# A graph-attention layer and a mixture of eight experts on eight cores: one load on another queue, W1 in four transfers, two rows spread by TensorE, and new engine orders

## The chip, the cores and the metric

The kernel runs on the 8 cores of one Trainium2 chip. Every core works on 16 of the 128 graphs and holds all weights. No core waits for another. The metric is the device time of one execution in microseconds (us), which the slowest core sets. The five engines of a core are named as in the profile: PE is TensorE (PEld is its weight load), ACT is ScalarE, DVE is VectorE, POOL is GpSimd, SP is SyncE. SP and ACT can both start DMA transfers, each on a queue of its own.

## The reference

x and adj have the shape (128, 128, 128): 128 graphs, 128 nodes, 128 features or 128 neighbours. What is computed:

```
h  = layernorm(x);  Wh = h @ W
e  = leaky_relu(s1[:, :, None] + s2[:, None, :])       # s1 = Wh @ a1, s2 = Wh @ a2
P  = softmax(where(adj > 0, e, -9e15), axis=2)
x1 = x + gelu(layernorm(P @ Wh) * gnn_gamma + gnn_beta)
y  = layernorm(layernorm(x1)) * ffn_gamma + ffn_beta   # layernorm of the block, then that of the FFN
w  = softmax over the two largest of y @ Wr + br       # two experts of eight, others 0
out = x1 + sum over e of w[e] * (gelu(y @ W1[e] + b1[e]) @ W2[e] + b2[e])
```

Everything is float32. The outer layernorms have no gain; gamma and beta of the graph layer multiply along the feature axis, which lies along the free axis of a tile here.

## The kernel before, in words

**Blocks.** The 16 graphs of a core go through in five blocks of 2, 3, 4, 4 and 3 graphs (`BLOCKS`). A tile has the 128 nodes or features on the partitions and up to four graphs side by side. Blocks 0 and 1 are the early ones (`EARLY_BLOCKS`): they compute the values `x_norm @ [W, W a1, W a2]` first and mix afterwards. Blocks 2 to 4 get the node scores from POOL and DVE and mix ahead of the projection.

**Stages of a block**, by the names that the order tables use: `norm_stats` (statistics on DVE L539, the inverse root on POOL L364), `normalise` (DVE L562), `node_scores` (for the early blocks a transpose of x_norm on PE and a copy x_normT on ACT L478), `values` (PE L863, then DVE copies the node terms out, L625, and ACT the values, L483), `mask` (DVE L605 turns adj into 0 or a large negative number), `scores` (PE spreads a column, L826, DVE adds, takes leaky relu and the row maximum, L638 to L646), `softmax` (ACT L491), `probT` (PE transposes, ACT copies, L501), `project` (PE L908, DVE statistics of h and gain, POOL scale), `affine` (DVE L676, ACT gelu L511, POOL or DVE add), `ffn_stats`, `ffn_norm` (DVE L562, PE transposes, ACT xn_hi and xn L521 and L523, POOL xn_lo), `logits`, `gates`, `gatesT`, `bias_term`.

**Experts.** `up.b.e` is the first product of block b and expert e: for each half of the 256 hidden units three matmuls (L816, L817, L822), because y and W1 are both split into a high and a low part and three of the four products are kept. Three PSUM banks (`hid_bank`) take the halves in turn, and ACT empties each with a gelu (L455). `down.b.e` is the second product (L784, in float32, so each matmul counts twice in the trace) into one of two banks (`y_bank`), and DVE adds it to the result with the gate as its factor (L556). W1_hi is a rounding of W1 made by ACT (L465, four instructions, `split_W1_hi`), and W1_lo is the rest, made by DVE (L282, `split_W1_lo`); `up.0.e` needs the part that holds expert e.

**Order.** No scheduler runs. For each engine a table `PROGRAM` names the stages in the order in which the engine runs them, and semaphores hold a stage until what it reads is there. `warm.0` on PE is a matmul of the identity with itself into a bank that nobody reads. `turn_rows.0` makes a spread copy of W a and turns the rows of b1. An engine never skips a stage that waits.

**Loads.** SP starts x0, x1, adj1, the whole of W1, gamma and beta of the graph layer (each repeated over 128 partitions by the DMA), the small rows, W2 and then the blocks 2 to 4. ACT starts W, a and adj0.

## Time and profile before

| what | us |
|---|---|
| median of 3 runs | 152.75 |
| lowest and highest | 152.47, 153.37 |
| profiled execution, device time | 153.46 |
| its slowest core (core 0), first to last instruction | 151.4 |
| its fastest cores (1 and 3) | 148.5 |
| PE busy in core 0 | 134.6 (89%) |
| DVE, ACT, POOL busy in core 0 | 105.5, 82.1, 42.1 |

Busy time says how much an engine had to do, not that it set the end. The profile gives the span of each core, from its first to its last instruction; the device time of the same execution is 2.06 us longer than the longest span. PE is busy nine tenths or more of nearly every slice after the first quarter of the span, and it has gaps only at the start. The granted clock of TensorE is 1.000 on core 0 and between 0.966 and 1.000 on the others.

### The profile page before, as it was taken

How to read it: one execution, taken by the hardware profiler on the slowest of the kernel's cores; microseconds unless marked ns; L12 is line 12 of the kernel's file. 1: busy time of each engine (PE TensorE's matmuls, PEld its weight loads, DVE VectorE, ACT ScalarE, POOL GpSimd, SP SyncE). 2: the span in 40 equal slices, each digit the busy share in tenths (PEclk: the TensorE clock that was granted, in tenths of full speed). 3: DMA queues.
4: the chain of work that ended last, by engine and by line, in shares of the span. 5: the costliest groups of instructions: out<-in, count | busy, mean ns of one | idle time of the engine just before them, and what ended most of it. 6: DMA issues, size and time to landing. Idle time of an engine off the chain costs nothing.

```text
span 151.4 us, 2930 instructions; the slowest of 8 cores (148.5 to 151.4 us)
## 1 busy us (share of the span) xinstructions
PE 134.6 (89%) x932; PEld 125.2 (83%) x932; DVE 105.5 (70%) x462; ACT 82.1 (54%) x160; POOL 42.1 (28%) x74
## 2 busy tenths in 40 slices
PE   0633848999999999999999999999999999999992
PEld 0321737999999999999899989989888999999991
DVE  0517898849998989899859959697571786326053
ACT  3003934778487954579644299573656340641900
POOL 5202233725732384326151432122320400000000
PEclk9999999999999999999999999999999999999999
DMA  4673993000000100000010000000020000020001
GB/s 117 178 155 92 274 271 98 0 0 0 6 0 2 40 1 0 0 0 4 0 54 4 0 0 0 0 6 2 0 69 0 4 0 0 0 74 0 0 0 52
DMA packets 9152, 5.70 MB, mean 38 GB/s; under 512 B 929, under 2 KB 8626, under 8 KB 9138
## 3 DMA queue, kind: packets, MB, share of 16 engines
q1 hardware_dynamic: 8720, 5.33, 13.1%
q10 hardware_dynamic: 418, 0.20, 0.5%
q8 instruction: 7, 0.11, 0.3%
q14 instruction: 7, 0.06, 0.1%
HBM read 4.47 MB, written 1.05 MB: 36 GB/s over the span
## 4 chain that ended last, share of the span: by engine, by line
PE 83%; DMA 6%; DVE 5%; POOL 2%; issue 1%; ACT 1%; ACTq 1%; DVEq 0%
PE y_bank L784 37%; PE hid_bank L816 10%; PE hid_bank L817 10%; PE hid_bank L822 10%; DMA adj_in<-adj_dram 6%; PE bank_b L908 3%; PE bank_a L920 2%; PE hid_bank L833 2%; PE bank_b L826 2%; PE bank_c L895 2%; PE bank_a L826 2%; DVE acc L556 1%; PE bank_c L826 1%; POOL rstd_f L364 1%; PE bank_a L934 1%
## 5 line engine op out<-in xcount | busy, mean ns | idle before, releaser
L784 PE MATMUL y_bank<-W_sb,hid 128*128 128x128 f32 x504 | 60.6, 276 | 0.1
L784 PEld LDWEIGHTS y_bank<-W_sb,hid 128*128 128x128 f32 x504 | 59.2, 192 | 0.9 <-issue 0.3
L455 ACT ACTIVATE hid<-hid_bank,b_sb 128x384 f32<-128x384 f32 (+2 forms) x80 | 44.8, 601 | 27.2 <-PE hid_bank L822 22.0
L556 DVE SCALAR_TENSOR_TENSOR acc<-y_bank,gate,acc 128x128 f32<-128x128 f32 x126 | 36.1, 343 | 19.6 <-PE y_bank L784 19.3
L816 PE MATMUL hid_bank<-xn_hi,W_lo 128*128 128x384 f32 (+2 forms) x80 | 30.4, 380 | 0.0
L817 PE MATMUL hid_bank<-xn_hi,W_hi 128*128 128x384 f32 (+2 forms) x80 | 28.3, 353 | 0.0
L822 PE MATMUL hid_bank<-xn_lo,W_hi 128*128 128x384 f32 (+2 forms) x80 | 27.4, 353 | 0.0
L816 PEld LDWEIGHTS hid_bank<-xn_hi,W_lo 128*128 128x128 f32 x80 | 15.6, 195 | 1.3 <-ACT hid L455 0.2
L822 PEld LDWEIGHTS hid_bank<-xn_lo,W_hi 128*128 128x128 f32 x80 | 15.3, 192 | 1.4
L817 PEld LDWEIGHTS hid_bank<-xn_hi,W_hi 128*128 128x128 f32 x80 | 15.6, 195 | 1.0
L427 POOL TENSOR_TENSOR xn_lo<-xn,xn_hi 128x384 fp32r<-128x384 f32 (+2 forms) x5 | 6.0, 1190 | 20.3 <-ACT xn L523 20.3
L394 POOL TENSOR_TENSOR x_Wa<-x_norm,Wa 128x512 f32<-128x512 f32 (+1 forms) x6 | 7.0, 1186 | 5.8 <-DVE x_norm L562 5.8
L491 ACT ACTIVATE prob<-score,neg_max 128x128 f32<-128x128 f32 x16 | 6.2, 391 | 2.1 <-DVE neg_max L646 2.1
L412 POOL TENSOR_TENSOR x<-x_in,h_act 128x384 f32<-128x384 f32 (+1 forms) x4 | 4.6, 1154 | 7.4 <-ACT h_act L511 7.4
L433 POOL TENSOR_TENSOR top_exp<-e_base,top_gap 128x3 f32<-128x3 f32 (+2 forms) x5 | 4.4, 881 | 7.8 <-DVE top_gap L712 7.7
L562 DVE TENSOR_SCALAR y_norm<-x,mv_f,rstd_f 128x128 f32<-128x128 f32 x16 | 4.5, 342 | 2.6 <-POOL rstd_f L364 2.6
L562 DVE TENSOR_SCALAR x_norm<-x_in,mv_a,rstd_a 128x128 f32<-128x128 f32 x16 | 5.2, 385 | 1.4 <-POOL rstd_a L364 1.4
L521 ACT ACTIVATE xn_hi<-bank_a,ffn_beta_sb,ffn_gamma_sb 128x384 fp32r<-128x384 f32 (+2 forms) x5 | 3.5, 691 | 4.8 <-PE bank_a L826 4.7
L511 ACT ACTIVATE h_act<-h_affine 128x384 f32<-128x384 f32 (+2 forms) x5 | 2.7, 546 | 6.0 <-DVE h_affine L676 6.0
L539 DVE BATCH_NORM_STATS2 st_a<-x_in 128x6 f32<-128x128 f32 x16 | 3.6, 279 | 2.8 <-DMA x_in<-x_dram 2.8
L539 DVE BATCH_NORM_STATS2 st_h<-bank_b 128x6 f32<-128x128 f32 x16 | 3.6, 285 | 2.6 <-PE bank_b L908 2.5
L403 POOL TENSOR_TENSOR scale_h<-mv_h,sum_eps 128x3 f32<-128x3 f32 (+2 forms) x5 | 1.0, 195 | 15.6 <-DVE mv_h L543 15.6
(123 smaller groups left out, 176.5 us busy)
## 6 DMA issues: line engine op xcount, KB each, us to landing
W_sb<-L_ffn_W_dram SPq DMA_DIRECT2D x1, 1024.0 KB, 12.0
x_in<-x_dram SPq DMA_DIRECT2D x2, 256.0 KB, 7.2
adj_in<-adj_dram SPq DMA_DIRECT2D x2, 256.0 KB, 5.9
out_dram<-acc SPq DMA_DIRECT2D x2, 256.0 KB, 2.2
x_in<-x_dram SPq DMA_DIRECT2D x2, 192.0 KB, 4.3
adj_in<-adj_dram SPq DMA_DIRECT2D x2, 192.0 KB, 6.6
out_dram<-acc SPq DMA_DIRECT2D x2, 192.0 KB, 2.1
x_in<-x_dram SPq DMA_DIRECT2D x1, 128.0 KB, 3.1
```

Source lines behind the costliest of these rows:

```text
L394: ins = g.tensor_tensor(x_Wa[q][:, r, 0:n, :], x_norm[q][:, 0:n, :], Wa[:, r:r + 1, :].to_broadcast([128, n, D]), ALU.mult)
L427: g.tensor_tensor(xn_lo[q][:, 0:n * N], xn[q][:, 0:n * N], xn_hi[q][:, 0:n * N].bitcast(F32), ALU.subtract).then_inc(f_lo, 1)
L455: a.activation(hid[e % NH][:, h, 0:tokens], hid_bank[m % NHB][:, 0:tokens], ACT.Gelu, bias=b1_sb[:, m:m + 1]).then_inc(act[m], 1)
L491: ins = a.activation(prob[q][:, j, :], score[q][:, j, :], ACT.Exp, bias=neg_max[q][:, j:j + 1], accum_out=prob_sum[q][:, j:j + 1])
L539: ins = v.bn_stats(st[:, j, :], src[j])
L556: ins = v.scalar_tensor_tensor(acc[q][:, j, :], down_at(b, e, j), gate[q][:, j, e:e + 1], acc[q][:, j, :], ALU.mult, ALU.add)
L562: ins = v.tensor_scalar(dst[:, j, :], src[j], mv[:, j, 0:1], rstd[:, j:j + 1], ALU.subtract, ALU.mult)
L784: ins = t.matmul(down_at(b, e, j), hid[e % NH][:, h, cols], W2_sb[:, e * HH + h, :], start=(h == 0), stop=(h == HH - 1))
L816: t.matmul(dst, W1_lo[:, e, cols], xn_hi[q][:, 0:tokens], start=True, stop=False)
L817: t.matmul(dst, W1_hi[:, e, cols], xn_hi[q][:, 0:tokens], start=False, stop=False)
L822: t.matmul(dst, W1_hi[:, e, cols], xn_lo[q][:, 0:tokens], start=False, stop=True).then_inc(up[m], 1)
L826: ins = t.transpose(ap[:, j * 128:(j + 1) * 128], src[j], ident[:, :])
```

## The change

**Loads.** adj0 is started by SP, second after x0, instead of by ACT, third. W1 comes in four transfers of two experts each, with a semaphore each, so that each of the four `split_W1_hi` stages waits for its own part. gamma and beta come as one row each to one partition, started by ACT. A new PE stage `spread_gnn` multiplies a column of ones with that row pair, and a new ACT stage of the same name copies the result from a hidden bank to `gnn_sb`, from where DVE reads both. DVE's `project.0` waits for that copy instead of for the two DMAs.

**Semaphores.** Five one-use semaphores of POOL's constants become one that counts to five. Nothing is computed in another way there.

**Orders.** All four tables are rewritten. On PE `probT.1` and `project.1` now stand ahead of `ffn_norm.0` and so ahead of the first expert, `node_scores.1` stands ahead of `scores.0`, and there are six dummy matmuls instead of eight.

```diff
@@ PROGRAM (the tables; one line of PE's stands for all)
-        spread_a.0 node_scores.0 warm.0 values.0 scores.0 probT.0 project.0 node_scores.1 warm.0 values.1 scores.1
+        spread_a.0 spread_gnn.0 node_scores.0 warm.0 warm.0 values.0 warm.0 node_scores.1 scores.0 warm.0 values.1
...
@@ SP
-            load_x(0)
-            for b in range(1, EARLY_BLOCKS):
+            for b in range(EARLY_BLOCKS):
                 load_x(b)
                 load_adj(b)
-            sp.dma_start(W1_sb[:, :, :], W1.rearrange("e k h -> k e h")).then_inc(W1_loaded, 16)
-            sp.dma_start(gnn_gamma_sb[:, :], gnn_gamma.partition_broadcast(128)).then_inc(gnn_loaded, 16)
-            sp.dma_start(gnn_beta_sb[:, :], gnn_beta.partition_broadcast(128)).then_inc(gnn_loaded, 16)
+            for part in range(W1_PARTS):
+                own = slice(part * (E // W1_PARTS), (part + 1) * (E // W1_PARTS))
+                sp.dma_start(W1_sb[:, own, :], W1.rearrange("e k h -> k e h")[:, own, :]).then_inc(W1_loaded[part], 16)
...
@@ ACT
-            scalar.dma_start(adj_in[0][:, :, :], adj.rearrange("b t f -> t b f")[:, 0:BLOCKS[0], :]).then_inc(adj_loaded[0], 16)
+            scalar.dma_start(gnn_row[:, 0:D], gnn_gamma.unsqueeze(0)).then_inc(gnn_loaded, 16)
+            scalar.dma_start(gnn_row[:, D:2 * D], gnn_beta.unsqueeze(0)).then_inc(gnn_loaded, 16)
...
-                    scalar.wait_ge(W1_loaded, 16)
+                    scalar.wait_ge(W1_loaded[b], 16)
                     a.copy(W1_hi[:, part, :], W1_sb[:, part, :]).then_inc(W1_hi_ready, 1)
+                if stage == "spread_gnn":
+                    scalar.wait_ge(gnn_spread, 1)
+                    a.copy(gnn_sb[:, :], hid_bank[0][:, 0:2 * D]).then_inc(gnn_copied, 1)
...
@@ DVE
-                        dve.wait_ge(gnn_loaded, 32)
+                        dve.wait_ge(gnn_copied, 1)
...
@@ PE
+                if stage == "spread_gnn":
+                    pe.wait_ge(ones_ready, 1)
+                    pe.wait_ge(gnn_loaded, 32)
+                    t.matmul(hid_bank[0][:, 0:2 * D], ones_row[:, :], gnn_row[:, :], start=True, stop=True).then_inc(gnn_spread, 1)
                 if stage == "turn_rows":
+                    pe.wait_ge(gnn_copied, 1)
```

What the tables make of the start of the program is shown engine by engine. In the rows the digit behind a name is the block (or, for banks, the bank).

VectorE before, from the normalising of block 0 to the row maximum of its scores:

```order
L562 TENSOR_SCALAR x_norm0<-x_in0,mv_a0,rstd_a0 128x128 x2
L579 TENSOR_TENSOR W_a<-hid_bank1,W_Wa 128x256
L582 TENSOR_REDUCE W_Wa<-W_a 128x2
L605 TENSOR_SCALAR mask0<-adj_in0 128x256
L625 COPY node_terms0<-bank_c 128x4
L539 BN_STATS st_a1<-x_in1 128x6 x3
L543 BN_AGGR mv_a1<-st_a1 128x2 x3
L638 SCALAR_TENSOR_TENSOR mask0<-bank_b,node_terms0,mask0 128x128 x2
L643 SCALAR_TENSOR_TENSOR score0<-mask0 128x256
L646 TENSOR_REDUCE neg_max0<-score0 128x2
```

VectorE in the changed kernel, the same place:

```order
L568 TENSOR_SCALAR x_norm0<-x_in0,mv_a0,rstd_a0 128x128 x2
L545 BN_STATS st_a1<-x_in1 128x6 x3
L549 BN_AGGR mv_a1<-st_a1 128x2 x3
L585 TENSOR_TENSOR W_a<-hid_bank1,W_Wa 128x256
L588 TENSOR_REDUCE W_Wa<-W_a 128x2
L611 TENSOR_SCALAR mask0<-adj_in0 128x256
L568 TENSOR_SCALAR x_norm1<-x_in1,mv_a1,rstd_a1 128x128 x3
L631 COPY node_terms0<-bank_c 128x4
L611 TENSOR_SCALAR mask1<-adj_in1 128x384
L644 SCALAR_TENSOR_TENSOR mask0<-bank_b,node_terms0,mask0 128x128 x2
L649 SCALAR_TENSOR_TENSOR score0<-mask0 128x256
L652 TENSOR_REDUCE neg_max0<-score0 128x2
```

The statistics of x1 moved ahead of the product W_a, and the normalising and the mask of block 1 moved ahead of the scores of block 0.

TensorE before, from the scores of block 0 to the projection of block 1 (`hid_bank2<-ident` is the dummy; the L816 to L822 rows are the first expert):

```order
L826 MATMUL bank_b<-ident,node_terms0 128x128 x2
L826 MATMUL bank_c<-ident,prob0 128x128 x2
L908 MATMUL bank_b<-value0,probT0 128x128 x2
L826 MATMUL y_bank0<-ident,x_norm1 128x128 x3
...
L826 MATMUL bank_c<-ident,prob1 128x128 x3
L816 MATMUL hid_bank0<-xn_hi0,W1_lo 128x256
L817 MATMUL hid_bank0<-xn_hi0,W1_hi 128x256
L816 MATMUL hid_bank1<-xn_hi0,W1_lo 128x256
L817 MATMUL hid_bank1<-xn_hi0,W1_hi 128x256
L822 MATMUL hid_bank0<-xn_lo0,W1_hi 128x256
L822 MATMUL hid_bank1<-xn_lo0,W1_hi 128x256
L908 MATMUL bank_b<-value1,probT1 128x128 x3
```

TensorE in the changed kernel, from the transposes of x_norm1 to the first expert:

```order
L832 MATMUL y_bank0<-ident,x_norm1 128x128 x3
L832 MATMUL bank_b<-ident,node_terms0 128x128 x2
L839 MATMUL hid_bank2<-ident 128x128
L875 MATMUL y_bank1<-W_Wa,x_normT1 128x130 x3
L832 MATMUL y_bank0<-ident,node_terms1 128x128 x3
L832 MATMUL bank_c<-ident,prob0 128x128 x2
L920 MATMUL bank_b<-value0,probT0 128x128 x2
L832 MATMUL bank_c<-ident,prob1 128x128 x3
L920 MATMUL bank_b<-value1,probT1 128x128 x3
...
L932 MATMUL bank_a<-Wr_sb,xn0 128x8 x2
L822 MATMUL hid_bank0<-xn_hi0,W1_lo 128x256
```

Block 1 is now interleaved with block 0 stage by stage, and its projection stands before the first expert.

ScalarE before, from its first copy on:

```order
L478 COPY x_normT0<-bank_b 128x256
L483 COPY value0<-bank_c 128x260
L491 ACTIVATE prob0,prob_sum0<-score0,neg_max0 128x128 x2
L501 COPY probT0<-bank_c 128x256
L465 CAST W1_hi<-W1_sb 128x512 x4
L478 COPY x_normT1<-y_bank0 128x384
L511 ACT_TABLE_LOAD
L511 ACTIVATE h_act0<-h_affine0 128x256
```

ScalarE in the changed kernel, from its first copy on:

```order
L484 COPY x_normT0<-bank_b 128x256
L471 COPY gnn_sb<-hid_bank0 128x256
L467 CAST W1_hi<-W1_sb 128x512
L489 COPY value0<-bank_c 128x260
L484 COPY x_normT1<-y_bank0 128x384
L497 ACTIVATE prob0,prob_sum0<-score0,neg_max0 128x128 x2
L467 CAST W1_hi<-W1_sb 128x512
L507 COPY probT0<-bank_c 128x256
L467 CAST W1_hi<-W1_sb 128x512
L489 COPY value1<-y_bank1 128x390
L497 ACTIVATE prob1,prob_sum1<-score1,neg_max1 128x128 x3
L517 ACT_TABLE_LOAD
```

The four roundings of W1 stood together behind probT0; the first now stands ahead of value0 and the copy of x_normT1. Both softmaxes of the early blocks stand ahead of the first gelu, so that the table loads between are two fewer.

## Rows read from the trace of the kernel before

**Rows 1.** Cores: span of each and its mean granted clock.

```profile
core 0: 151.4 us, clock 1.000
core 1: 148.5 us, clock 0.989
...
core 7: 150.0 us, clock 0.966
```

**Rows 2.** Core 0, chain that ended last: start us, us, what.

```profile
1.87 9.06 DMA adj_in<-adj_dram
...
30.66 1.28 PE bank_b L908 x6
```

**Rows 3.** Core 0, windows: stretch, length, busy of each engine, clock, DMA.

```profile
29.03:147.19 118.16, 117.99 (x869) 112.37 (x868) 86.23 (x381) 70.31 (x133) 32.51 (x39) 1.00 0.03 9
```

**Rows 4.** Core 1, timeline, the start of the program.

```profile
3.88 0.49 DVE L539 BATCH_NORM_STATS2 st_a<-x_in 128x6 f32<-128x128 f32 x2 [2.84 <-DMA x_in<-x_dram]
3.94 1.19 PE L838 MATMUL hid_bank<-a_row,ones_row 1*128 1x256 f32 x2 [3.94 <-DMA a_row<-L_gnn_a_dram]
5.78 0.60 DVE L562 TENSOR_SCALAR x_norm<-x_in,mv_a,rstd_a 128x128 f32<-128x128 f32 x2 [1.12 <-POOL rstd_a L364]
6.74 0.42 DVE L582 TENSOR_REDUCE W_Wa<-W_a 128x2 f32<-128x256 f32 x1
7.58 1.24 PE L863 MATMUL bank_c<-W_Wa,x_normT 128*128 128x130 f32 x4
8.93 0.67 DVE L539 BATCH_NORM_STATS2 st_a<-x_in 128x6 f32<-128x128 f32 x3
9.07 0.69 PE L826 MATMUL bank_b<-ident,node_terms 128*128 128x128 f32 x2 [0.26 <-DVE node_terms L625]
9.64 0.31 DVE L543 BATCH_NORM_AGGREGATE mv_a<-st_a 128x2 f32<-128x6 f32 x3
10.94 0.42 DVE L646 TENSOR_REDUCE neg_max<-score 128x2 f32<-128x256 f32 x1
```

**Rows 5.** Core 1, timeline, from the second block's normalising to the first expert.

```profile
13.32 2.18 ACT L465 CAST W_hi<-W_sb 128x512 fp32r<-128x512 f32 x4
13.47 1.23 PE L908 MATMUL bank_b<-value,probT 128*128 128x128 f32 x4 [0.46 <-ACT probT L501]
14.81 0.49 DVE L539 BATCH_NORM_STATS2 st_h<-bank_b 128x6 f32<-128x128 f32 x2
16.71 0.61 DVE L676 SCALAR_TENSOR_TENSOR h_affine<-h_gain,scale_h,gnn_beta_sb 128x128 f32<-128x128 f32 x2
21.42 0.86 DVE L638 SCALAR_TENSOR_TENSOR mask<-y_bank,node_terms,mask 128x128 f32<-128x128 f32 x3
21.56 0.69 PE L826 MATMUL bank_a<-ident,y_norm 128*128 128x128 f32 x2 [0.46 <-DVE y_norm L562]
26.41 0.36 PE L816 MATMUL hid_bank<-xn_hi,W_lo 128*128 128x256 f32 x1
28.37 0.84 ACT L455 ACTIVATE hid<-hid_bank,b_sb 128x256 f32<-128x256 f32 x2
```

**Rows 6.** Core 1, chain that ended last, stretch 20 to 32 us.

```profile
23.38 1.28 ACT L491
...
29.14 0.21 PE hid_bank L816
...
31.30 0.12 PE hid_bank L816
```

**Rows 7.** Core 0, DMA issues from 1.75 to 2.35 us: size, us to landing.

```profile
W_sb<-L_ffn_W_dram SPq DMA_DIRECT2D x1, 1024.0 KB, 12.0
adj_in<-adj_dram SPq DMA_DIRECT2D x1, 192.0 KB, 8.0
```

**Rows 8.** Core 4, timeline of VectorE.

```profile
16.59 0.50 DVE L539 BATCH_NORM_STATS2 st_h<-bank_b 128x6 f32<-128x128 f32 x2 [1.02 <-DMA gnn_beta_sb<-L_gnn_beta_dram]
```

**Rows 9.** Core 7, timeline of VectorE, its first instruction on x0.

```profile
4.61 0.49 DVE L539 BATCH_NORM_STATS2 st_a<-x_in 128x6 f32<-128x128 f32 x2 [3.57 <-DMA x_in<-x_dram]
```

More of the change, by code:

```diff
@@ L66 @@
     """,
     "DVE": """
-        norm_stats.0 normalise.0 W_a.0 mask.0 values.0 norm_stats.1 scores.0 probT.0 normalise.1 mask.1
-        split_W1_lo.0 project.0 split_b2.0 affine.0 split_W1_lo.1 ffn_stats.0 split_W1_lo.2 values.1 split_W1_lo.3
-        ffn_norm.0 scores.1 norm_stats.2 logits.0 mask.2 gates.0 probT.1 project.1 affine.1 normalise.2 bias_term.0
-        down.0.0 ffn_stats.1 down.0.1 down.0.2 node_scores.2 ffn_norm.1 down.0.3 scores.2 down.0.4 down.0.5 logits.1
-        gates.1 probT.2 norm_stats.3 down.0.6 down.0.7 normalise.3 bias_term.1 down.1.0 project.2 affine.2 mask.3
@@ L78 @@
-        down.4.3 down.4.4 down.4.5 down.4.6 down.4.7
+        norm_stats.0 normalise.0 norm_stats.1 W_a.0 mask.0 normalise.1 values.0 mask.1 scores.0 values.1
+        split_W1_lo.0 scores.1 probT.0 project.0 split_b2.0 probT.1 affine.0 split_W1_lo.1 ffn_stats.0 split_W1_lo.2
+        split_W1_lo.3 ffn_norm.0 norm_stats.2 mask.2 project.1 logits.0 gates.0 affine.1 normalise.2 bias_term.0
+        down.0.0 down.0.1 ffn_stats.1 down.0.2 node_scores.2 ffn_norm.1 down.0.3 scores.2 down.0.4 down.0.5
@@ new lines @@
+        norm_stats.3 mask.3 logits.1 gates.1 normalise.3 down.0.6 down.0.7 probT.2 project.2 bias_term.1 affine.2
+        down.1.0 node_scores.3 down.1.1 ffn_stats.2 down.1.2 down.1.3 ffn_norm.2 norm_stats.4 scores.3 down.1.4
+        normalise.4 down.1.5 down.1.6 logits.2 probT.3 gates.2 project.3 down.1.7 affine.3 bias_term.2 down.2.0
+        down.2.1 node_scores.4 down.2.2 ffn_stats.3 ffn_norm.3 mask.4 scores.4 down.2.3 down.2.4 down.2.5 logits.3
+        gates.3 down.2.6 down.2.7 probT.4 project.4 affine.4 bias_term.3 down.3.0 ffn_stats.4 ffn_norm.4 down.3.1
```

81 lines of the change are left out of this document (40 added, 41 removed).

## The prediction

> **What bounds the kernel now.** I read the cores first, since the slowest sets the time. They do not agree: core 1 needs 148.5 us, core 7 150.0 and core 0 151.4, at nearly one clock [rows 1]. Next I read the windows of core 0 from its first expert matmul on. Over 118.16 us PE is busy for 117.99, while DVE, ACT and POOL have room [rows 3]. So from the first expert on, every core is one long run of TensorE work. The start of that run explains the difference between the cores: it begins at 29.03 in core 0 and at 26.41 in core 1 [rows 3, 5], and from there both take 122.4 and 122.1 us to the end of their spans (151.4 - 29.03, 148.5 - 26.41). The time is therefore the moment of the first expert, plus the PE work that stands behind it, plus nothing else of note.
>
> Then the chain of core 0 says why it is late: 9.06 us of it is the landing of adj0 [rows 2], started by ACT at 1.87. DVE needs it for mask.0, right behind the sum of W_a, which ends at 7.16 where nothing is late [rows 4], and gets it at 10.93. Core 4 loses 1.02 us of DVE's time on the landing of beta [rows 8]. Core 7 gets x0 at 4.61 where core 1 gets it at 3.88 [rows 4, 9]. So three loads make stragglers, and the change touches two of them. In the device time 2.06 us lie around the longest span (153.46 - 151.4). The median of the runs is 0.71 below the profiled execution, so the slowest core of a usual run has a span of about 150.7.
>
> **The change part by part.** I work the start out on core 1, which no load holds up, and come to the stragglers behind it.
>
> *The Wa column.* DVE now runs norm_stats.1 between x_norm.0 and W_a. That is 0.67 + 0.31 and two small gaps, about 1.0 [rows 4]. x_norm.0 ends at 6.38, so the statistics end at 7.4, and the product and the sum of W_a (0.42 each, the second in rows 4) at 8.3 instead of 7.16. PE's values.0 starts at 8.35 instead of 7.58 [rows 4]: 0.8 later.
>
> *Scores of block 0.* Behind values.0 PE now has a dummy and the three transposes of x_norm.1. The four matmuls of values.0 hold the engine some 0.9 (1.24 to the last result, less the latency of one), and the dummy's two passes at 0.21 each 0.4; x_norm.1 is there at about 9.5, since POOL's inverse root and mask.0 are done by 8.6 and three pieces cost 0.85 (two cost 0.60 at 5.78) [rows 4]. The transposes start at 9.7, take 3 x 0.21 = 0.64, and scores.0 starts at 10.4 instead of 9.07: 1.3 later. From there to the first exponential it was 2.3 (9.07 to 11.36) [rows 4] and stays so: 12.65.
>
> *Projection of block 0.* PE takes scores.1 before probT.0, and DVE takes all of scores.1 before project.0. values.1 needs the copy of x_normT1 (11.2) and PE free of the dummy (11.25). Six matmuls take 1.7 (four took 1.24, two more at 0.21), so the node terms are out at 13.15 and the three transposes done at 14.1. DVE's scores.1 takes 2.0 (0.86 for the first step in rows 5, and leaky relu and maximum for three graphs about 0.56 each, half as much again as the 0.42 of two), to 16.2. PE's probT.0 starts behind scores.1, and project.0, 1.23 long, ends at 16.2 as well [rows 5]. The statistics of h start at 16.35 instead of 14.81, and gamma's row has long been spread. In the old order h_affine came 1.9 behind them [rows 5]; the sum for block 1 adds 0.15 in between, so h_affine starts at 18.4 to 18.55 instead of 16.71: 1.8 later. From h_affine to the transposes of y_norm it was 4.85 (16.71 to 21.56) with two of the W1_lo pieces in between [rows 5], and both are in between again: 23.4.
>
> *First expert.* This is where the new order wins its delay back. In the old order the exponentials of block 1, with a table load of 1.28 us ahead of them [rows 6], stood between y and the first expert, because probT.1 stood there on PE. That is why 4.85 us passed between 21.56 and 26.41 [rows 5]. Now probT.1 and project.1 are done by about 22.3, in the time in which POOL and DVE prepare y. What is left is xn_hi and xn, then the logits: 1.86 from the transposes to the logits and 0.85 for these at 0.21 each. 23.4 + 1.86 + 0.85 = 26.1. The first expert starts 0.3 us sooner than in core 1 before. I keep 25.6 to 27.2 for it: the early end if DVE's idle gaps of the old order close, the late end if every gap that I set at 0.03 is as large as the 0.15 between instructions of different engines.
>
> *Work behind the first expert.* project.1 leaves the PE-bound run. It is 1.28 us there (six matmuls at 0.21) [rows 2]. The four first experts now stand without a down between them, and each of the three banks must be emptied by ACT before PE fills it again: eight gelus at 0.42 [rows 5] against 24 matmuls. At 0.12 a matmul PE would wait about 0.4 in all, at 0.21 not at all. gatesT.0 waits for DVE, which has project.1's statistics ahead of the logits: ready at about 30.2, against PE at 30.0 to 30.6. So I put 0.4 against the 1.28. The rest of the tables behind this point holds the same instructions, and since PE has only 0.17 us idle in 118 [rows 3], another order can win nothing and can lose. At the end, four gelus stand between up.4.7 and down.4.7, but down.4.6 covers them (12 passes of 128 columns, 1.3 us at half of the 0.21 of rows 2 each, against a gelu of 384 columns, some 0.6). I take 0 and keep up to 1.5.
>
> *The clock.* The granted clock reads 1.000 in this stretch [rows 3]. A matmul of 256 columns is issued every 0.21 us until about 30.4 and every 0.12 after it in core 1 [rows 6]: the 1.2 GHz and then the 2.4 GHz level. PE had been in steady work since the dummies behind y's transposes when it rose. Now it works from project.1 on with two short gaps and two dummies fewer. I take the same length at the lower level; each further us at it costs half a us.
>
> *The loads.* adj0 (128 KB) joins SP's queue in front of x1, and all bytes ahead of it are those of x0. x0 is in use at 3.88 [rows 4], so adj0 should land before 5, and mask.0 asks for it at 8.3. x1 moves back by 128 KB; it is asked for at 6.4. The two rows follow a on ACT's queue. a was started at 1.26 and used at 3.94 [rows 4], so they should be there by 5.4, against 5.9, when PE would have to start `spread_gnn` so as not to be late for x_norm.0 at 6.4. Nothing is lost then. The other end is adj0's 9.06 on that queue [rows 2]: then PE would stand until 11.4 and the kernel lose 5 us. I take 0, since a 1 KB transfer is like a's and not like adj0's. SP has three transfers more to issue for W1 and two repeated rows less; the small rows and W2 behind them are asked for much later, at 17 us and more. ACT's copy of the spread rows fits behind x_normT0, where ACT has nothing else to do. The POOL semaphores cost nothing.
>
> *W1's first part.* It is asked for at about 7.9 on ACT. It may come until 9.75 without making x_normT1 late: 0.62 for the rounding (2.18 for four, overlapped, [rows 5]) and 0.38 for value0 stand before a copy due at 10.75. In core 0 adj1 landed at 9.8 and all of W1 at 14.3 [rows 7], so a quarter would be there at about 10.9, 1.1 late; in a core that is not late, before 9.
>
> **The sum.** Core 1: 26.1 + 122.1 - 1.28 + 0.4 = 147.3, from 148.5. What made cores 0 and 4 slow is gone or shrunk to 1.1. A late x0 stays: core 7 had a span 1.5 above core 1 [rows 1]. So the slowest core is 147.3 + 1.5 = 148.8, and the device time 148.8 + 2.06 = 150.9 us. That is 1.9 below the median.
>
> **The rivals.**
>
> *The late core stays late (B).* If it is not the queue but the core's share of all transfers that was late, adj0 lands at 10.93 again. For this speaks that adj1, on SP's queue, took 8.0 us in core 0, nearly as long as adj0's 9.06 [rows 2, 7]. Against it speaks that adj0 stood third among ACT's transfers and now stands second in a queue whose first, x0, comes in time. mask.0 would end at 11.2, x_norm.1 at 12.1, and scores.0 start at 12.85 instead of 10.4: 2.4 later, so 147.3 + 2.4 + 2.06 = 151.8. Together with W1's first part late by 1.1 behind it, up to 152.4.
>
> The Trainium skill bears on this ("DMA: Bandwidth & Descriptors", section "Rules for kernel authors"): queues of SP and ACT feed the same 16 DMA engines and interleave, so that spreading transfers over them saves issue time only. By that rule the move of adj0 brings only its earlier place in line, and B is what a late core would do. This trace agrees as far as adj1's 8.0 beside adj0's 9.06 goes.
>
> *ACT stands before W1's first part (C).* The quarters of W1 share the DMA engines, and the wait for the first now stands ahead of value0 and x_normT1 on ACT, and behind those of values.1, scores.1 and the softmax of block 0. If the first quarter came only with the rest, at 14.3, x_normT1 would start at 15.3 instead of 10.75: 4.5 later, 147.3 + 4.5 + 2.06 = 153.9, slower. It starts to cost at a landing of 9.75 and makes the kernel slower from about 14. Against it speaks that the parts are queued one behind the other.
>
> *The tail loses what the start wins (D).* DVE is at 73% behind the first expert (86.23 of 118.16) [rows 3], but nearly full in the first blocks. If PE waits there or stays at 1.2 GHz for 2 us longer, 1.0 to 1.5 is lost: 152.2.
>
> **How the numbers follow.** My forecast has a chance of 0.58, B 0.18, C 0.10 and D 0.14. This kernel's runs can tell about 0.5% from no change: faster is below 152.0, slower above 153.5. Faster takes 0.54 of my forecast, 0.09 of B and 0.04 of D, 0.67. Slower takes most of C, and a little of B and D for the ends of their prices, 0.13. The rest is 0.20. The predicted time is 150.9. The first expert's bounds, 25.6 and 27.2, give 150.4 to 152.0; a core without a late x0 takes off up to 1.0, and B and D reach 152.4 and C 153.9. I give 149.5 to 153.3.
>
> **What would show it.** In the profile after: the spans of the cores within 2 us of each other, the slowest one with a late first instruction on x0; mask.0 in no core waiting for adj0; no DVE wait for gamma or beta; the first L822 matmul at 25.6 to 27.2 in a core that is on time, with no exponential between the logits and it; the span less that moment about 121.2 instead of 122.1. I am wrong on the start if scores.1 or the projection of block 0 ends later than 16.9, on the tail if that difference is above 122, and on the loads if ACT's first rounding of W1 starts behind 10 in most cores.

## The result and the profile after

The changed kernel takes 151.37 us (median of 20 runs, 150.38 to 153.54), against 152.81 for the kernel before in runs taken beside them (20 runs, 151.75 to 155.61). The ratio is 0.990 with an interval of 0.988 to 0.993: about 1% faster. 150.9 had been forecast, with 149.5 to 153.3 as the range. In some executions, whatever the kernel, the cores of one die show a lower granted clock and the time is some per cent longer; the ratios, and the figures over all executions of a kernel, leave these out.

The profiled execution took 151.06 us. Its cores:

```profile
core 0: 148.9 us, clock 0.954
core 1: 146.4 us, clock 0.965
...
core 4: 148.2 us, clock 0.954
...
core 7: 148.2 us, clock 0.954
```

Against [rows 1] core 0 went from 151.4 to 148.9, core 1 from 148.5 to 146.4 and core 7 from 150.0 to 148.2. Core 4, at 150.5 before, stands at 148.2, and the other four at 146.4 to 146.7. Over all executions of the two kernels the picture is the same: the fastest core of a run fell from 148.3 to 146.3 on the mean, the middle one from 149.3 to 147.5, the slowest from 151.0 to 149.2. So every core gained about 2, and the distance from the fastest to the slowest, 2.7 before, is 2.9 now. Which core is the late one changes from run to run.

The page of core 0 shows where the time was won. Busy us, then two rows of tenths in 40 slices of 3.7 us:

```profile
span 148.9 us, 2930 instructions; the slowest of 8 cores (146.4 to 148.9 us)
PE 134.3 (90%) x930; PEld 125.1 (84%) x930; DVE 104.8 (70%) x462; ACT 79.9 (54%) x159; POOL 41.6 (28%) x74
...
PE   0759357999999999999999999999999999999991
...
PEclk9999855589999999999999999999999999999999
```

PE's work did not change (134.3 us busy, 134.6 before). Its solid row of nines begins one slice earlier. The new sight is the clock: three slices at 5, that is half of the full clock, or the 1.2 GHz level.

From the first expert matmul on (columns: stretch, length, PE busy, PEld, DVE, ACT, POOL, granted clock, DMA share, GB/s), core 0:

```profile
26.62:144.70 118.08, 117.72 (x862) 111.95 (x863) 85.62 (x387) 68.53 (x131) 34.21 (x42) 0.98 0.03 9
```

This answers to [rows 3]: the run of PE work is still without gaps (0.36 us idle in 118), and it starts at 26.62 where it started at 29.03.

Averaged over the 8 cores of a profiled execution, a span falls into the moment of the first expert and two pieces behind it, block 0's stretch and the rest. This table is worked out from the timelines of all cores, the same way for every kernel, and the experiments are read by it. Each run's own columns are the mean over its cores:

| kernel | first expert | to gatesT.0 | first expert to up.1.0 (block 0) | up.1.0 to the end | span |
|---|---|---|---|---|---|
| before | 27.35 | 2.55 | 15.48 | 106.80 | 149.62 |
| after | 25.14 | 4.75 | 14.98 | 107.11 | 147.24 |

The first expert comes 2.2 us sooner, block 0's stretch is 0.5 shorter, and the blocks behind it take 0.3 longer. Sum: 2.4 per core, and nine tenths of it is the start. (gatesT.0 lies inside the block 0 stretch; it now stands behind four experts instead of one.)

The first 30 us of core 1 after, where no load is late (start, duration, engine, line, operation, and in brackets the idle time before it with what ended it):

```profile
5.32 1.19 PE L853 MATMUL hid_bank<-gnn_row,ones_row 1*128 1x256 f32 x2 [0.49 <-DMA gnn_row<-L_gnn_beta_dram]
...
7.92 0.42 DVE L588 TENSOR_REDUCE W_Wa<-W_a 128x2 f32<-128x256 f32 x1
8.25 0.28 DVE L611 TENSOR_SCALAR mask<-adj_in 128x256 f32<-128x256 f32 x1
...
8.61 0.62 ACT L467 CAST W_hi<-W_sb 128x512 fp32r<-128x512 f32 x1 [0.55 <-DMA W_sb<-L_ffn_W_dram]
...
10.49 0.38 PE L832 MATMUL bank_b<-ident,node_terms 128*128 128x128 f32 x2
...
11.23 0.94 PE L875 MATMUL y_bank<-W_Wa,x_normT 128*128 128x130 f32 x6
...
12.36 0.15 DVE L631 COPY node_terms<-y_bank 128x6 f32<-128x6 f32 x1
...
15.18 0.49 DVE L545 BATCH_NORM_STATS2 st_h<-bank_b 128x6 f32<-128x128 f32 x2
...
17.15 0.61 DVE L682 SCALAR_TENSOR_TENSOR h_affine<-h_gain,scale_h,gnn_sb 128x128 f32<-128x128 f32 x2
...
21.92 0.69 PE L832 MATMUL bank_a<-ident,y_norm 128*128 128x128 f32 x2 [0.47 <-DVE y_norm L568]
...
24.66 0.56 PE L822 MATMUL hid_bank<-xn_hi,W_lo 128*128 128x256 f32 x1
```

Three things to see. mask.0 (L611) waits for nothing, so adj0 is in time. The first rounding of W1 waits 0.55 us only. And values.1 at 11.23 takes six matmuls in 0.94 us, where four took more before [rows 4]: PE was at its upper level here.

### The profile page after: what moved, and what is told of

It is laid out like the page before. It is cut to its first block, busy times and chain, and to the rows that moved or that the text cites. A ratio compares the mean times of both kernels' runs of the same rounds, so it can differ in the third digit from the quotient of the medians.

```text
span 148.9 us, 2930 instructions; the slowest of 8 cores (146.4 to 148.9 us)
## 1 busy us (share of the span) xinstructions
PE 134.3 (90%) x930; PEld 125.1 (84%) x930; DVE 104.8 (70%) x462; ACT 79.9 (54%) x159; POOL 41.6 (28%) x74
## 4 chain that ended last, share of the span: by engine, by line
PE 78%; DVE 9%; DMA 4%; issue 2%; ACT 2%; POOL 1%; SPq 1%; DVEq 0%; ACTq 0%
PE y_bank L790 36%; PE hid_bank L822 10%; PE hid_bank L823 10%; PE hid_bank L828 10%; DMA x_in<-x_dram 4%; PE bank_a L932 3%; DVE acc L562 2%; PE bank_b L920 2%; PE bank_b L832 2%; PE bank_a L832 2%; PE bank_c L907 1%; PE y_bank L875 1%; ACT L457 1%; PE bank_c L875 1%; PE y_bank L832 1%
## 5 line engine op out<-in xcount | busy, mean ns | idle before, releaser
L822 PE MATMUL hid_bank<-xn_hi,W_lo 128*128 128x384 f32 (+2 forms) x80 | 30.7, 384 | 0.2 <-ACT hid L457 0.2
L823 PE MATMUL hid_bank<-xn_hi,W_hi 128*128 128x384 f32 (+2 forms) x80 | 28.8, 360 | 0.0
L828 PE MATMUL hid_bank<-xn_lo,W_hi 128*128 128x384 f32 (+2 forms) x80 | 27.9, 359 | 0.0
L822 PEld LDWEIGHTS hid_bank<-xn_hi,W_lo 128*128 128x128 f32 x80 | 16.1, 201 | 1.9 <-ACT hid L457 0.5
L828 PEld LDWEIGHTS hid_bank<-xn_lo,W_hi 128*128 128x128 f32 x80 | 15.9, 200 | 1.4
L823 PEld LDWEIGHTS hid_bank<-xn_hi,W_hi 128*128 128x128 f32 x80 | 16.1, 201 | 0.9
L764 DVE TENSOR_TENSOR acc<-bank_a,x 128x384 f32<-128x384 f32 (+2 forms) x5 | 2.9, 579 | 6.6 <-PE bank_a L946 6.6
L568 DVE TENSOR_SCALAR x_norm<-x_in,mv_a,rstd_a 128x128 f32<-128x128 f32 x16 | 4.6, 342 | 1.6 <-POOL rstd_a L365 1.4
```

Source lines behind the costliest of these rows:

```text
L568: ins = v.tensor_scalar(dst[:, j, :], src[j], mv[:, j, 0:1], rstd[:, j:j + 1], ALU.subtract, ALU.mult)
L822: t.matmul(dst, W1_lo[:, e, cols], xn_hi[q][:, 0:tokens], start=True, stop=False)
L823: t.matmul(dst, W1_hi[:, e, cols], xn_hi[q][:, 0:tokens], start=False, stop=False)
L828: t.matmul(dst, W1_hi[:, e, cols], xn_lo[q][:, 0:tokens], start=False, stop=True).then_inc(up[m], 1)
```

## The experiments

Each ran on a chip beside runs of the kernel before; a ratio is to these, with its 95% interval. Where an experiment is built on another, its diff is against that one.

### The new orders on the old loads

```diff
@@ e1 against after: SP, ACT and DVE load as before; the stages spread_gnn.0 are gone from the tables
-                    scalar.wait_ge(W1_loaded[b], 16)
+                    scalar.wait_ge(W1_loaded, 16)
```

> The new order tables alone; loads, W1 and gamma/beta as before. Theory O (the gain is in the orders, which take the exponentials of block 1 off the way to the first expert): a core that no load holds up keeps the span of about 146.4 of the changed kernel, and the time is 151.5 to 152.0. Theory L (the gain is in the loads): 152.5 or more, with adj0 late in some cores and mask.0 waiting for it. W1 comes as one transfer here, so ACT's first rounding should start at 11 or later in every core, and hold back value0 and x_normT1 by 1 to 3 us; if that price is real, the time can even be above 153.

Measured: 154.25 us, ratio 1.009 (1.005 to 1.013): slower than before. ACT of core 0 shows why:

```profile
14.15 0.62 ACT L465 CAST W_hi<-W_sb 128x512 fp32r<-128x512 f32 x1 [6.42 <-DMA W_sb<-L_ffn_W_dram]
14.67 0.37 ACT L483 COPY value<-bank_c 128x260 f32<-128x260 f32 x1
14.94 0.48 ACT L478 COPY x_normT<-y_bank 128x384 f32<-128x384 f32 x1
```

The rounding stands ahead of the copy x_normT1, and ACT idles 6.42 us for all of W1. The first expert comes at 29.17 on the mean, 1.8 later than before. This is the mechanism of rival C: it is real, and the new loads take it away (what the four transfers do in this comes below). The new tables alone lose; they need the new loads.

### The new loads on the old orders

```diff
@@ e2 against before: SP, ACT and the waits as after; in the tables only this is added (PE; ACT alike)
-        spread_a.0 node_scores.0 warm.0 values.0 ...
+        spread_a.0 spread_gnn.0 node_scores.0 warm.0 values.0 ...
```

> The new loads alone (adj0 second on SP, W1 in four, gamma and beta as rows spread by TensorE), the old order tables with the two new stages put in. Theory L: 151.4 to 151.9, the cores within 2 us of each other. Theory O: 152.4 to 152.8; the fastest core stays at 148.5, since its first expert waits for the exponentials of block 1 at 26.4 as before, and only the late cores gain.

Measured: 0.996 (0.991 to 1.001), from only three executions of the 14, so no clear difference. Their fastest cores stand at 148.5, as before (148.3). The first expert is at 26.91 (27.35), so in the profiled executions the loads alone give 0.4 to a mean core, and nothing to a core that was in time. That is theory O's picture.

### W1 in one transfer again

```diff
@@ e5 against after
-            for part in range(W1_PARTS):
-                own = slice(part * (E // W1_PARTS), (part + 1) * (E // W1_PARTS))
-                sp.dma_start(W1_sb[:, own, :], W1.rearrange("e k h -> k e h")[:, own, :]).then_inc(W1_loaded[part], 16)
+            sp.dma_start(W1_sb[:, :, :], W1.rearrange("e k h -> k e h")).then_inc(W1_loaded[0], 16)
...
-                    scalar.wait_ge(W1_loaded[b], 16)
+                    scalar.wait_ge(W1_loaded[0], 16)
```

> The changed kernel with W1 in one transfer, all else as changed. Theory W (the orders put a wait for W1 ahead of value0 and x_normT1 on ScalarE, and only the four transfers make it short): the first rounding starts at 12.5 to 14.3 instead of 8 to 10, the first expert at 28.5 to 30 instead of 24.4 to 26.6, the time is 153.8 to 154.5 as in the kernel with the new orders alone. Rival (that kernel was slow because of adj0 and gamma and beta): 151.2 to 152.

Measured: 152.42 us, 0.995 (0.992 to 0.998). A core that had to wait:

```profile
11.09 0.62 ACT L465 CAST W_hi<-W_sb 128x512 fp32r<-128x512 f32 x1 [3.33 <-DMA W_sb<-L_ffn_W_dram]
```

The roundings start at 10.6 to 11.9, against 8.0 to 9.7 after, and the first expert moves from 25.14 to 26.31. So the four transfers are worth about 1.2 us per core. The time lies between the two theories: the wait is there, but W1 as a whole comes sooner than theory W took it to. The whole of W1 landed 7.8 to 9.1 us after its issue here, but 10.3 to 11.9 in the kernel with the new orders on the old loads. The two differ in their loads by adj0's queue and by the rows repeated over 128 partitions, which are queued behind W1 in the latter.

### The rows of gamma and beta by DMA again

```diff
@@ e10 against after: no spread_gnn on PE and ACT; SP, behind W1
+            sp.dma_start(gnn_sb[:, 0:D], gnn_gamma.partition_broadcast(128)).then_inc(gnn_loaded, 16)
+            sp.dma_start(gnn_sb[:, D:2 * D], gnn_beta.partition_broadcast(128)).then_inc(gnn_loaded, 16)
```

> The changed kernel with gamma and beta repeated over the partitions by SP's transfers behind W1, as before, and without the two new stages. Theory G (beta came late in some cores and that set their end): 151.7 to 152.3, with a wait of VectorE for beta at its first statistics of h in some core. Rival (h is now ready 1 to 2 us later than before, and beta is there by then): 151.1 to 151.6.

Measured: 151.85 us, 0.992 (0.988 to 0.996), which overlaps the change's own interval. The first expert is at 25.56, 0.4 later. The parts of W1 land 6.8 to 8.3 us after their issue, 5.7 to 7.3 after the change. The two figures are the median of the four parts, for the core with the lowest and the one with the highest. No DVE instruction waits for gamma or beta here, so theory G's wait is not there. PE is freed of the rows, and W1 pays: on balance the spreading by TensorE is worth some 0.4 us per core, which the times do not tell from nothing.

### adj0 back on ACT's queue

```diff
@@ e9 against after
-            for b in range(EARLY_BLOCKS):
+            load_x(0)
+            for b in range(1, EARLY_BLOCKS):
                 load_x(b)
                 load_adj(b)
...
+            scalar.dma_start(adj_in[0][:, :, :], adj.rearrange("b t f -> t b f")[:, 0:BLOCKS[0], :]).then_inc(adj_loaded[0], 16)
             scalar.dma_start(gnn_row[:, 0:D], gnn_gamma.unsqueeze(0)).then_inc(gnn_loaded, 16)
```

> The changed kernel with adj0 started by ScalarE again, third behind W and a, and the two rows behind it. Rival B of the forecast in its own terms (the queue of adj0 does not matter): 151.2 to 151.6. Theory Q (the place of adj0 matters because mask.0 stands ahead of everything of VectorE): adj0 lands at 7 to 11, x1 lands sooner by its 128 KB, the slowest core waits for mask.0, and the time is 151.8 to 152.6.

Measured: 151.75 us, 0.990 (0.985 to 0.994). No difference to adj0 on SP's queue can be told in the time. Two waits of core 0 (us in total, times, longest), and the second of them in core 2:

```profile
PE hid_bank L855 <- DMA gnn_row<-L_gnn_beta_dram: 3.3, 1, 3.3
...
DVE mask L613 <- DMA adj_in<-adj_dram: 0.5, 1, 0.5
...
DVE mask L613 <- DMA adj_in<-adj_dram: 2.3, 1, 2.3
```

The mask waits for adj0 in four cores: 0.5 to 1.0 us in three and 2.3 in core 2. adj0 lands at 6.8 to 10.6 us, as theory Q had it, where it landed at 3.7 to 5.1 after the change; mask.0 asks for it at about 8, which hides most of that. The rows, now behind it, hold PE for 1.5 to 3.3 us, and the first expert is at 26.22 (25.14 after). x1 is in use at 5.9 to 6.7, and no core waits for it. So the equal time is a sum of a loss and a gain: this kernel's fastest cores are at 147.4 (146.3 after), its slowest at 149.5 (149.2).

### x1 ahead of adj0

```diff
@@ e4 against after, SP
             for b in range(EARLY_BLOCKS):
                 load_x(b)
+            for b in range(EARLY_BLOCKS):
                 load_adj(b)
```

> The changed kernel with SP's queue in the order x0, x1, adj0, adj1. Theory X: x1 lands 0.7 us sooner, no core waits for it by more than 1 us, the slowest core gains about 1 us: 150.4 to 150.9. Rival (a late core is late with whatever it loads at that time): adj0 takes x1's place as the late one, mask.0 or mask.1 waits, and the time stays at 151.2 to 151.6.

Measured: 149.86 us, 0.981 (0.978 to 0.985), so 1.5 us better than the change. Its cores:

```profile
core 0: 147.0 us, clock 0.965
...
core 2: 146.2 us, clock 0.965
core 3: 147.7 us, clock 0.954
...
core 7: 147.5 us, clock 0.952
```

The spans lie within 1.5 us of each other. Over all its runs the fastest core is at 146.2, as after the change, and the slowest at 147.7 instead of 149.2. The only wait for a load that DVE still has is that for x0; x1 and both adjacencies are in time in every core. The gain is larger than theory X's own 150.4 to 150.9. So half of the 2.9 us by which the slowest core was late was x1's, behind adj0's 128 KB.

### The Wa column ahead of the statistics of block 1

```diff
@@ e3 against after, DVE's table
-        norm_stats.0 normalise.0 norm_stats.1 W_a.0 mask.0 normalise.1
+        norm_stats.0 normalise.0 W_a.0 norm_stats.1 mask.0 normalise.1
```

> The changed kernel with W_a.0 ahead of norm_stats.1 on VectorE. In the profile of the changed kernel x1 landed at 7.9 in core 0 and held up W_a behind it. Theory X (the late x1 sets the slowest core): values.0 no longer waits for x1, but node_scores.1 still does and stands ahead of scores.0 on TensorE, so at most 0.5 us is won: 150.9 to 151.4. Rival: the order of the two does not matter, 151.2 to 151.6, since x_norm.1 becomes later by what W_a becomes sooner.

Measured: 151.59 us, 0.991 (0.988 to 0.995): no gain. In core 1 the sum of W_a now starts at 6.64 instead of 7.92, and DVE then stands for x1 all the same:

```profile
6.64 0.42 DVE L588 TENSOR_REDUCE W_Wa<-W_a 128x2 f32<-128x256 f32 x1
...
7.71 0.68 DVE L545 BATCH_NORM_STATS2 st_a<-x_in 128x6 f32<-128x128 f32 x3 [0.64 <-DMA x_in<-x_dram]
```

The column was not what block 1 waited for, so its 0.8 us of delay (a term of the forecast, and measured) was free. Putting it first gains nothing: over all executions the fastest core is at 147.1 (146.3 after), the slowest at 149.4 (149.2).

### project.1 back behind the first expert, on PE alone

Built on the kernel with x1 ahead of adj0.

```diff
@@ e7 against e4, PE's table
-        scores.1 probT.0 project.0 probT.1 project.1 turn_rows.0 ffn_norm.0 warm.0 warm.0 logits.0 up.0.0 up.0.1
+        scores.1 probT.0 project.0 probT.1 turn_rows.0 ffn_norm.0 warm.0 warm.0 logits.0 up.0.0 project.1 up.0.1
```

> x loaded first, and project.1 on TensorE behind the first expert again, as in the kernel before; probT.1 stays ahead. The forecast's term (project.1 leaves the PE-bound run, 1.28 us) says 151.0 to 151.3. Rival (project.1 filled time at the lower clock level and its place costs about what the waits for ScalarE's gelus cost now): 149.8 to 150.4.

Measured: 154.04 us, 1.006 (1.003 to 1.010), 4.2 above the kernel it is built on and outside both ranges. DVE of core 0:

```profile
27.38 0.70 DVE L546 BATCH_NORM_STATS2 st_h<-bank_b 128x6 f32<-128x128 f32 x3 [4.23 <-PE bank_b L921]
```

DVE has project.1 ahead of logits.0 in its table. It stands 4.23 us, the gates come late, and PE stands for them: gatesT.0 comes 7.9 us behind the first expert instead of 4.7. An order is one over all engines; a stage moved on one of them alone costs more than it ever held.

### project.1 back on PE and on DVE

```diff
@@ e11 against e4; PE's table as in e7, and DVE's
-        split_W1_lo.3 ffn_norm.0 norm_stats.2 mask.2 project.1 logits.0 gates.0 affine.1
+        split_W1_lo.3 ffn_norm.0 norm_stats.2 mask.2 logits.0 gates.0 project.1 affine.1
```

> x loaded first, and project.1 behind the first expert on TensorE and behind gates.0 on VectorE, so that the logits no longer wait for it as they did when only TensorE's part was moved (154.04). If the forecast's term is right (1.28 us of PE work enter the PE-bound run, 0.4 of ScalarE's pace are covered): 150.6 to 151.2. Rival (the four first experts wait for the banks and the gates anyway, so that project.1 fills waits): 149.7 to 150.3.

Measured: 151.66 us, 0.992 (0.988 to 0.996), 1.8 above the kernel with x1 first and above both ranges. The block 0 stretch grows from 15.00 to 16.60, the first expert stays (24.92 for 24.77). The first 16 us behind the first expert of core 1 (columns as in the windows above), here:

```profile
24.99:40.99 16.00, 14.84 (x113) 14.29 (x114) 14.24 (x60) 8.93 (x21) 8.81 (x12) 0.91 0.00 2
```

and with project.1 ahead of the first expert:

```profile
25.20:41.20 16.00, 15.89 (x120) 15.57 (x121) 14.13 (x60) 10.82 (x26) 9.53 (x12) 0.90 0.01 2
```

PE idles 1.16 us in the one and 0.11 in the other, at nearly the same clock (0.91 and 0.90). The idle time comes behind gatesT.0, in one piece, in the wait of a second product of an expert for DVE to add an earlier one to the result:

```profile
34.94 1.13 PE L791 MATMUL y_bank<-W_sb,hid 128*128 128x128 f32 x8 [1.16 <-DVE acc L563]
```

Up to gatesT.0 PE does not idle in either kernel, and there project.1 can be priced: in core 1 gatesT.0 comes 5.07 us behind the first expert instead of 4.49, so the six matmuls cost 0.6. That is 1.28 at half, their price at the upper level. The mean over the cores is 0.8 (5.52 and 4.74). The rest of the 1.6 in core 1 is this wait. The block 0 stretch is 16.6 us in all eight cores, whatever their clock (0.953 to 0.966 over the span), and PE idles in it in seven of them, so in this order PE alone does not set it.

### The old tables behind scores.2

```diff
@@ e6 against e4, PE's table (all four go back to before's from here on)
-        ffn_norm.1 down.0.4 down.0.5 logits.1 up.1.0 down.0.6 probT.2 down.0.7 mix.2 up.1.1 up.1.2 gatesT.1
+        ffn_norm.1 down.0.4 down.0.5 logits.1 up.1.0 down.0.6 probT.2 down.0.7 mix.2 gatesT.1 up.1.1 up.1.2 down.1.0
```

> x loaded first (as in the kernel that took 149.86), and the order tables from scores.2 on (ScalarE: ffn_norm.1, GpSimd: logits.1) those of the kernel before. Theory T (the new order of blocks 1 to 4 loses 0.2 to 0.5 us against the old): 149.3 to 149.7. Rival (both tails are PE work without gaps): 149.7 to 150.1.

Measured: 150.51 us, 0.982 (0.975 to 0.989), above both ranges; the ratio is that of the kernel it is built on (0.981). The stretch from up.1.0 to the end is 107.01 against 107.12 on the mean, and no difference can be told from that. Core by core there is one: with the new tables no core of any kernel here has this piece under 107.0, and with the old ones back two cores have it at 106.8, as all cores had before, one at 106.9 and the others at 107.0 to 107.3.

### More dummy matmuls

```diff
@@ e8 against e4, PE's table
-        probT.1 project.1 turn_rows.0 ffn_norm.0 warm.0 warm.0 logits.0
+        probT.1 warm.0 warm.0 warm.0 warm.0 project.1 turn_rows.0 warm.0 ffn_norm.0 warm.0
+        warm.0 warm.0 logits.0
```

> x loaded first, and six dummy matmuls more on TensorE: four ahead of project.1, where it idles for 2 us, one ahead of ffn_norm.0, one ahead of the logits. Theory C (TensorE is at the 1.2 GHz level in the first experts because it idled before them): the matmuls of 256 columns are 0.12 apart instead of 0.21 from the first expert on, and 0.8 to 1.3 us are won: 148.6 to 149.1. Rival (the level stays, or ScalarE's gelus then set the pace of the four experts): 149.6 to 150.1.

Measured: 149.66 us, 0.977 (0.972 to 0.982); 0.2 below the kernel it is built on, with intervals that overlap. Only core 5 of the profiled execution has its first experts at the upper level:

```profile
24.51 0.37 PE L823 MATMUL hid_bank<-xn_hi,W_lo 128*128 128x256 f32 x1
...
24.72 0.28 PE L824 MATMUL hid_bank<-xn_hi,W_hi 128*128 128x256 f32 x1
...
24.84 0.28 PE L823 MATMUL hid_bank<-xn_hi,W_lo 128*128 128x256 f32 x1
...
25.92 0.39 PE L823 MATMUL hid_bank<-xn_hi,W_lo 128*128 128x256 f32 x1
```

The starts are 0.12 apart from 24.72 on, where core 1 after the change had 0.21 until 27.64. Its gatesT.0 comes 3.84 us behind the first expert (mean 4.53), and its span, 145.7, is the shortest. Then the banks show: from the end of the third expert half the start slips to 25.92, where ACT has just emptied a bank.

### Both, and the first rounding one stage later on ACT

```diff
@@ e12 against e8, ACT's table
-        node_scores.0 spread_gnn.0 split_W1_hi.0 values.0 node_scores.1 softmax.0
+        node_scores.0 spread_gnn.0 values.0 node_scores.1 split_W1_hi.0 softmax.0
```

> x loaded first, the six dummies more, and ScalarE's first rounding of W1 behind the copy of x_normT1 instead of ahead of value0, so that no wait for W1 stands ahead of block 1's values. If late parts of W1 still cost in the slow cores: 149.0 to 149.4, the cores within 1 us of each other. If they do not: 149.5 to 149.8, as with the dummies alone (149.66).

Measured: 149.54 us, 0.977 (0.972 to 0.981). This is the fastest kernel of the study: 2.3% below before and about 1.4% below the change (0.977 and 0.990). Its cores span 144.7 to 146.6 in the profiled execution, and five of them reach gatesT.0 within 4.0 to 4.2 us of the first expert. The time lies in the range for "if they do not". Against the kernels with x1 first and with more dummies its interval overlaps, so only the step to x1 first is shown beyond doubt.

The first expert and the pieces behind it, for the kernels above (means over 8 cores, as in the first table):

| kernel | first expert | to gatesT.0 | block 0 | up.1.0 to the end | span |
|---|---|---|---|---|---|
| new orders, old loads | 29.17 | 5.07 | 15.37 | 107.06 | 151.59 |
| W1 in one transfer | 26.31 | 4.80 | 15.07 | 107.06 | 148.45 |
| rows by DMA | 25.56 | 5.03 | 15.27 | 107.19 | 148.03 |
| adj0 on ACT's queue | 26.22 | 4.90 | 15.12 | 107.10 | 148.44 |
| x1 ahead of adj0 | 24.77 | 4.74 | 15.00 | 107.12 | 146.89 |
| and project.1 behind, PE alone | 24.90 | 7.88 | 18.71 | 107.06 | 150.68 |
| and project.1 behind, both | 24.92 | 5.52 | 16.60 | 107.17 | 148.70 |
| and old tables behind scores.2 | 24.72 | 4.89 | 15.15 | 107.01 | 146.88 |
| and more dummies | 24.77 | 4.53 | 14.77 | 107.12 | 146.66 |
| and rounding later | 24.45 | 4.26 | 14.51 | 107.11 | 146.07 |

## Where the prediction was right, and where it was not

The time came out 0.5 us above the forecast. But three of its terms missed, in both directions. In the profiled execution core 1 starts its first expert 1.4 sooner than forecast (24.66 for 26.1, under the stated bound of 25.6), needs 0.5 longer behind it, and the slowest core is 2.5 above core 1 instead of 1.5. Together that is 0.1 of 150.9, against a measured 151.06. That the total is so near is luck of signs; its steps are worse than it.

**What bounds the kernel: right.** First expert plus one run of PE work describes every kernel of the study. The stretch from up.1.0 to the end moves by 0.4 us in all of them, while the first expert moves by 4.7.

**The start of a core that is in time: too late by 1.4.** The forecast for core 1 against its trace:

| step | forecast | core 1 after |
|---|---|---|
| end of the sum of W_a | 8.3 | 8.34 |
| values.0 | 8.35 | 8.48 |
| scores.0 transposes | 10.4 | 10.49 |
| first exponential | 12.65 | 12.47 |
| node terms of block 1 | 13.15 | 12.36 |
| statistics of h | 16.35 | 15.18 |
| h_affine | 18.4 to 18.55 | 17.15 |
| transposes of y_norm | 23.4 | 21.92 |
| first expert | 26.1 | 24.66 |

The steps up to the first exponential fit within 0.2. The step that failed first is values.1, sized at "Six matmuls take 1.7": they took 0.94, and the three transposes behind them 0.54 to the last result. The term was taken from [rows 4], where PE was at its lower level. In the changed kernel PE has no gap over 0.3 us from 5.3 to 12.2 in core 1, and its granted clock is at the upper level from 11 to 17 (same columns as the windows above):

```profile
11.00:17.00 6.00, 3.19 (x19) 2.08 (x18) 5.72 (x20) 4.60 (x16) 0.89 (x2) 1.00 1.06 285
17.00:24.00 7.00, 4.14 (x17) 3.32 (x17) 6.25 (x26) 3.56 (x8) 1.75 (x3) 0.52 0.38 103
24.00:27.40 3.40, 3.40 (x16) 3.39 (x17) 3.10 (x22) 1.28 (x3) 3.00 (x5) 0.50 0.00 0
27.40:32.00 4.60, 4.60 (x40) 4.48 (x39) 3.23 (x14) 2.99 (x9) 2.59 (x5) 0.99 0.00 0
```

The clock is the number behind the last bracket. In cores 1, 2, 5 and 6 the six matmuls take 0.94 to 0.96, in cores 0, 4 and 7 1.5 to 1.6, near the 1.7 of the forecast, and in core 3 1.3. Two bounds for the values.1 term, one from either level, would have put the early end of the range for the first expert 0.8 lower, at 24.8 instead of 25.6. The six matmuls and the three transposes make 1.0 of the 1.4; the rest is smaller gaps between the steps of DVE from there to h_affine. From h_affine on the distances were right: 4.77 to the transposes (4.85 forecast) and 2.74 to the first expert (2.71). The central claim of the start, that the order wins its delay back because block 1's exponentials leave the gap ahead of the first expert, agrees with the trace: that gap was 4.85 [rows 5]. It is read from the traces alone; no run here puts probT.1 back behind the transposes.

**Work behind the first expert: the direction right, a term mis-sized.** 121.2 was forecast for core 1's rest; it is 121.74, from 122.1. The step that failed is "project.1 leaves the PE-bound run. It is 1.28 us there". That is its price at 0.21 a matmul. But the forecast also kept the length of the time at the lower level. Then what leaves that time is replaced in it by other work, which would have run at the upper level, and the gain is only 0.64. With this term the forecast's own sum gives 122.1 - 0.64 + 0.4 = 121.9. The experiment that puts project.1 back on both engines agrees: 0.6 up to gatesT.0 in core 1. Over the eight cores the rest is 122.1 after and 122.3 before, so less is won here than core 1 shows. In cores 0, 3, 4 and 7 it is 122.3 to 122.5, above the 122 from which the forecast called itself wrong on the tail.

The time at the lower level did not keep its length either. From the first expert to where the spacing turns from 0.21 to 0.12 it is 3.4 us before and 3.8 after, as a mean over the cores. The mean hides a spread: 2.8 to 3.0 in cores 1, 2 and 5 after, 3.6 in core 6, 4.2 in core 3, and 4.5 to 4.9 in cores 0, 4 and 7, the three with the longest spans. For core 7 against core 1 that makes two parts: 1.0 at the first expert (25.65 and 24.66) and 0.8 behind it. But a late start does not bring a long time at the lower level: core 3 starts first of all, at 24.35, and has 4.2, and with adj0 on ACT's queue core 0 starts at 26.79, as late as any there, and has 2.8. What sets this time in a core is open.

The blocks behind block 0 take 0.3 longer, where 0 was taken and up to 1.5 kept. With the old tables and the new loads this piece is 106.8, with the new tables 107.1. The old tables from scores.2 on gave 106.8 in two cores of eight only, and 107.0 on the mean. So part of the 0.3 lies in the new order of the later blocks, and the rest was not found.

The waits for banks that were put at 0.4 are there, but small at the lower level (chain of core 1: start, length):

```profile
26.93 0.29 PE hid_bank L822
...
27.43 0.21 PE hid_bank L828
27.64 0.12 PE hid_bank L822
```

0.29 in place of 0.21 is such a wait, and it recurs (0.31 at 28.35).

**The loads: wrong on what makes a core late.** "What made cores 0 and 4 slow is gone or shrunk to 1.1" failed, and with it the 1.5 between fastest and slowest (2.9 measured). adj0 and beta's repeated row are gone from the waits, as forecast: no core waits for adj0 and no DVE instruction for gamma or beta. But two other loads took their places. In core 0 it is x1, of which the prediction said only that it "moves back by 128 KB". The timeline and the chain of core 0:

```profile
7.89 0.68 DVE L545 BATCH_NORM_STATS2 st_a<-x_in 128x6 f32<-128x128 f32 x3 [1.39 <-DMA x_in<-x_dram]
...
1.78 6.08 DMA x_in<-x_dram
...
7.89 0.69 DVE st_a L545 x3
```

x1 was issued at 1.78 and took 6.08 us; in core 1 DVE had it at 6.55. In core 4 it is the row of beta:

```profile
6.77 1.19 PE L853 MATMUL hid_bank<-gnn_row,ones_row 1*128 1x256 f32 x2 [1.92 <-DMA gnn_row<-L_gnn_beta_dram]
```

PE stands 1.92 us, and `spread_gnn`, which the forecast put at "Nothing is lost", makes the transposes of x_norm late: they start at 7.89, against 6.69 in core 1. The reason given, that 1 KB would come as a's row did, held in most cores (4.6 to 5.7 us) and not in all (6.3 in core 2, 6.8 in core 4).

In core 7, the third with a long span, DVE stands 0.45 us for x1, and most of its distance to core 1 is that its PE is at the lower level in values.1 and for longer behind the first expert. x0, which the forecast named for the slowest core, is in use at 3.5 to 4.1 in all cores and makes none of them late.

So rival B's thought was right with another load as its carrier: the late core stays late, only not by adj0. x1 ahead of adj0 then took 1.5 us off the slowest core and nothing off the fastest. The rule of the Trainium skill cited with B ("DMA: Bandwidth & Descriptors", "Rules for kernel authors"), that SP's and ACT's queues feed the same 16 DMA engines, agrees with the run that moves adj0 back to ACT's queue: adj0, started there at 1.9, lands within 0.5 us of adj1, started by SP at 1.8, in seven of eight cores, early or late (6.6 to 10.8). That the two kernels take the same time (151.75 and 151.37) would not show it by itself, since the rows and x1 moved in line as well. What counted was the place in line: with x1 ahead of adj0 the same transfers on the same queues take 1.5 us less.

**Rival C: excluded for the reason given.** The first rounding of W1 starts at 8.0 to 9.2 in seven cores and at 9.69 in core 0, under the 9.75 from which it would cost. Without the four transfers part of its price is paid: 1.2 us per core. With all of the old loads the kernel is slower than before.

**Rival D** did not come as a loss, but its mechanisms are there in a small size: 0.4 us more at 1.2 GHz, which costs 0.2, and 0.3 in the blocks behind. Together that is 0.5 us.

## What to carry to other kernels

When an order is changed so that a wait moves, the loads must be put in the order of the new first uses: here the new tables alone were 0.9% slower, with the loads split and moved 1.0% faster, and with one load swapped once more 1.9% faster. Where a load takes the place of another in a queue, work out how late the displaced one may come, as for the one that is moved up. And a duration of TensorE read at one granted clock should be carried into a changed stretch with both levels as bounds; where the time at the lower level keeps its length, work that leaves it is worth its price at the upper level (0.6 us for 1.28 here).
